# Graph attention layer: first group normed by VectorE, weight scale in two steps, new order ahead of a loop of five rounds and behind it

### What is the reference?

```python
h = maximum(layernorm(x, eps=1e-05), 0.0)          # x: 64 graphs x 128 nodes x 384
q = heads(h @ Wq + bq); k = heads(h @ Wk + bk); v = heads(h @ Wv + bv)   # 6 heads of 64
scores = einsum('bhqd,bhkd->bhqk', q, k) / sqrt(64)
probs = softmax(scores + where(adj, 0.0, -9e15)[:, None])
ctx = einsum('bhqk,bhkd->bhqd', probs, v)
y = x + ctx @ Wf + bf
```

### What was edited?

The turns (the tables of numbers) are rewritten for groups 0 to 4 and for the groups behind the loop. The loop makes five rounds (groups 4 to 13) in place of three (4 to 9), so that only groups 14 and 15 are written out behind it. In group 0 the shift goes away; VectorE subtracts the mean and multiplies by the inverse deviation, and Relu moves behind the turn into the high and the low half. The scale of the weights loses its bounding step: TensorE multiplies by 1/1024 and adds a tiny number with one more small matmul. The first stretch of `keep_busy` has 11 matmuls in place of 15.

```diff
-SCALE_STEPS = 3
+SCALE_STEPS = 2
...
     0: {
-        "statistics": (38370, 38440, 38470, 38500), "project_qk": (-69816, -69815, -69814, 39310, 39320, 39330),
+        "statistics": (38370, 38430, 38470, 38480), "project_qk": (39310, 39310, 39310, 39310, 39320, 39350),
...
-        "transpose_second": (39590, 39600, 39610, 39620), "project_bias": (39360,),
+        "transpose_second": (39590, 39600, 39610, 39620), "project_bias": (39370,),
...
-        "bias_sum": (39340, 39350), "keep_busy": (39170, 39200, 39210), "turn_first": (39190, 39220, 39250, 39280),
-        "first_q": (39230, 39260, 39290, 39300), "sum_rows": (39180, 39240, 39270, 39340),
-        "reduce_first_rows": (38390, 38400, 38420), "reduce_rows": (38570, 38610, 38780), "reduce_bias": (38430,),
-        "scale": (38450, 38600, 38650, 38850), "scale_bias": (38670, 38800), "score_unscale": (38770,),
+        "bias_sum": (39320, 39370), "keep_busy": (39170, 39210, 39220), "turn_first": (39190, 39200, 39230, 39250),
+        "first_q": (39260, 39270, 39290, 39300), "sum_rows": (39180, 39240, 39280, 39340),
+        "reduce_first_rows": (38400, 38410, 38420), "reduce_rows": (38550, 38620, 38800), "reduce_bias": (38380,),
+        "scale": (38460, 38610, 38690, 38860), "scale_bias": (38540, 38780), "score_unscale": (38810,),
...
-        "first_shift": (38410, 38510, 38560, 38580), "normalize_first": (38560, 38610, 38630, 38640),
+        "normalize_first": (38440, 38490, 38560, 38570), "first_hi": (38630, 38640, 38660, 38670),
...
-LOOP, REPS = 4, 3
+LOOP, REPS = 4, 5
...
-KEEP_BUSY = (15, 4, 3)
+KEEP_BUSY = (11, 4, 3)
...
-            def normalize_first(group, b, i):
-                at = slice(b, b + 1)
-                act.wait_ge(shift_ready, min(b, len(first_parts) - 1) + 1)
-                nc.scalar.activation(h_sb[:, b, :], x_sb[0][:, b, :], ACT.Relu, bias=shift_by[0][:, at],
-                                     scale=rstd[0][:, at]).then_inc(h_ready, 1)
...
                 nc.scalar.activation(ht_parts[0][:, b, 0:C, :].rearrange("p s n -> p (s n)"), first_turned(b),
-                                     ACT.Copy).then_inc(first_hi_ready, 1)
+                                     ACT.Relu).then_inc(first_hi_ready, 1)
...
                 dve.wait_ge(rows_summed, n + 1)
-                nc.vector.tensor_scalar(w_bound[:, at], row_sum(n), TINY, 1.0 / ROWS_MOST, ALU.max, ALU.mult)\
-                    .then_inc(scale_step, 1)
+                nc.vector.tensor_scalar(w_unscale[:, at].bitcast(I32), row_sum(n).bitcast(I32), EXPONENT_BITS,
+                                        None, ALU.bitwise_and).then_inc(scale_step, 1)
                 dve.wait_ge(scale_step, before + 1)
-                nc.vector.tensor_scalar(w_unscale[:, at].bitcast(I32), w_bound[:, at].bitcast(I32), EXPONENT_BITS,
-                                        None, ALU.bitwise_and).then_inc(scale_step, 1)
-                dve.wait_ge(scale_step, before + 2)
                 nc.vector.reciprocal(w_scale[:, at], w_unscale[:, at]).then_inc(scale_step, 1)
...
-            def first_shift(group, n, i):
-                dve.wait_ge(rstd_ready, n + 1)
-                shift_graphs(0, first_parts[n])
+            def normalize_first(group, b, i):
+                at = slice(b, b + 1)
+                dve.wait_ge(rstd_ready, b + 1)
+                nc.vector.tensor_scalar(h_sb[:, b, :], x_sb[0][:, b, :], moments[0][:, b, 0:1], rstd[0][:, at],
+                                        ALU.subtract, ALU.mult).then_inc(first_h_ready, 1)
...
-                nc.vector.tensor_tensor(lo, first_turned(b), hi, ALU.subtract).then_inc(first_h_split, 1)
+                nc.vector.scalar_tensor_tensor(out=lo, in0=first_turned(b), scalar=0.0, in1=hi, op0=ALU.max,
+                                               op1=ALU.subtract).then_inc(first_h_split, 1)
...
+                nc.tensor.matmul(row_sum(n), parts_of_one[:], tiny[:], start=True, stop=False)
+                if n < 2:
+                    nc.tensor.matmul(row_sum(n), parts_of_one[:], bias_rows[:, n:n + 1], start=False, stop=False)
                 for c in range(C):
-                    last = nc.tensor.matmul(row_sum(n), ones[:], w_rows[:, n, c:c + 1], start=c == 0,
-                                            stop=n >= 2 and c == C - 1)
-                if n < 2:
-                    last = nc.tensor.matmul(row_sum(n), ones[:], bias_rows[:, n:n + 1], start=False, stop=True)
+                    last = nc.tensor.matmul(row_sum(n), parts_of_one[:], w_rows[:, n, c:c + 1], start=False,
+                                            stop=c == C - 1)
                 last.then_inc(rows_summed, 1)
```

More of the change, by code:

```diff
@@ L44 @@
 TURNS = {
-    "load": (-18036, -16566, -10822, -10793), "load_mask": (-20759,), "statistics": (-16803, -14830, -9605, -8910),
+    "load": (-18036, -16566, -10822, -10793), "load_mask": (-19990,), "statistics": (-16803, -14830, -9605, -8910),
     "aggregate": (-8706,), "inverse_deviation": (-8491,), "shift": (-7118,),
@@ L73 @@
[L73 to L78, removed]
@@ L109 @@
-    2: {
[L110 to L124, removed]
-    },
@@ new lines @@
+        "qk_hi": (38770, 38780, 38800, 38810, 38850, 38860), "qk_lo": (38790, 38830, 38840, 38850, 38870, 38880),
+        "project_v": (39330, 39360, 39380, 39400), "values_hi": (38870, 38880, 38890, 38970),
+        "values_lo": (38900, 38910, 38920, 39020), "additive_mask": (38820,),
+        "residual": (39410, 39420, 39430, 39440), "scores": (39390, 39450),
+        "mask_scores": (38930, 38950, 39110, 39120), "largest_score": (38940, 38970, 39140, 39150),
+        "exponentials": (38990, 39030, 39190, 39200), "probs_hi": (39060, 39090, 39230, 39270),
@@ new lines @@
+        "probs_lo": (39500, 39510, 39570, 39580), "transpose_probs": (39630, 39640, 39670, 39680),
+        "weigh_values": (39500, 39520, 39590, 39620), "normalize_ctx": (39190, 39300, 39320, 39380),
+        "ctx_hi": (39220, 39340, 39440, 39450), "ctx_lo": (39560, 39650, 39680, 39690),
+        "transpose_ctx": (39700, 39710, 39740, 39750), "project_out": (39640, 39650, 39700, 39730),
+        "finish": (39420, 39470, 39530, 39570), "store": (39760, 39780, 39830, 39850), "output_bias": (38890,),
@@ new lines @@
+        "transpose_second": (39590, 39600, 39610, 39620), "project_bias": (39370,),
+        "weight_scaled": (38920, 38920, 38920, 38920, 38920, 38920, 38920, 38920, 38920, 38920, 38940, 38950),
+        "bias_sum": (39320, 39370), "keep_busy": (39170, 39210, 39220), "turn_first": (39190, 39200, 39230, 39250),
+        "first_q": (39260, 39270, 39290, 39300), "sum_rows": (39180, 39240, 39280, 39340),
+        "reduce_first_rows": (38400, 38410, 38420), "reduce_rows": (38550, 38620, 38800), "reduce_bias": (38380,),
@@ new lines @@
+        "scale": (38460, 38610, 38690, 38860), "scale_bias": (38540, 38780), "score_unscale": (38810,),
+        "output_unscale": (39390,),
+        "weight_hi": (38610, 38620, 38650, 38680, 38690, 38730, 38740, 38750, 38760, 38900, 38910, 39250),
+        "weight_rest": (38500, 38580, 38590, 38700, 38720, 38730, 38740, 38760, 38770, 38500, 38500, 38500),
+        "weight_lo": (39590, 39590, 39590, 39590, 39590, 39590, 39590, 39590, 39590, 39590, 39600, 39630),
+        "first_moments": (38390, 38450, 38510, 38520), "first_inverse": (39280, 39290, 39300, 39310),
@@ new lines @@
+        "normalize_first": (38440, 38490, 38560, 38570), "first_hi": (38630, 38640, 38660, 38670),
+        "first_lo": (38530, 38600, 38630, 38640), "bias_term": (38700, 38710, 38720), "set_ones": (39330, 39340),
+    },
+    1: {
+        "statistics": (28650, 28660, 28670, 28680), "aggregate": (28710,), "inverse_deviation": (29350,),
+        "shift": (28750,), "normalize": (28790, 28820, 28830, 28840), "normed_lo": (29360, 29380, 29390, 29400),
+        "project_qk": (29410, 29420, 29430, 29440, 29470, 29480), "qk_hi": (29040, 29050, 29070, 29100, 29170, 29180),
+        "qk_lo": (29060, 29070, 29090, 29100, 29160, 29170), "project_v": (29460, 29490, 29530, 29540),
+        "values_hi": (29160, 29240, 29280, 29290), "values_lo": (29180, 29230, 29240, 29250),
+        "additive_mask": (29050,), "residual": (29450, 29460, 29470, 29480), "scores": (29510, 29550),
+        "mask_scores": (29200, 29210, 29330, 29340), "largest_score": (29220, 29260, 29430, 29440),
+        "exponentials": (29300, 29330, 29470, 29480), "probs_hi": (29320, 29360, 29490, 29520),
+        "probs_lo": (29620, 29640, 29730, 29740), "transpose_probs": (29690, 29730, 29790, 29800),
+        "weigh_values": (29660, 29720, 29760, 29810), "normalize_ctx": (29460, 29550, 29630, 29720),
+        "ctx_hi": (29510, 29600, 29740, 29750), "ctx_lo": (29750, 29800, 29840, 29850),
+        "transpose_ctx": (29810, 29820, 29880, 29900), "project_out": (29820, 29830, 29890, 29900),
+        "finish": (29760, 29770, 29820, 29910), "store": (29890, 29970, 29980, 30015),
+    },
@@ new lines @@
+    2: {
```

(145 more changed lines are left out.)

131 lines of the change are left out of this document (removed).

### Where does the old version spend its time?

The page is one execution under the profiler, slowest core; times in us unless marked ns, Lnnn a source line. Parts: engine busy times, 40 slices in busy tenths (PEclk is TensorE's granted clock), DMA queues, the critical chain, the costliest instruction groups (busy, mean ns, idle before and its releaser), DMA issues.

```text
span 473.5 us, 12912 instructions
## 1 busy us (share of the span) xinstructions
PE 461.8 (98%) x4457; PEld 273.0 (58%) x4457; DVE 369.9 (78%) x746; ACT 366.1 (77%) x820; POOL 303.6 (64%) x307
## 2 busy tenths in 40 slices
PE   7989999999999999999999999999999999999996
PEld 3645556556465565746556475665646556464763
DVE  5988979868888696886869688695987788687954
ACT  4879898876887887877788787788878877876950
POOL 3376767777678565767756576765667577533852
PEclk9999999999999999999999999999999999999999
DMA  8153959989979797896959679694969979776995
GB/s 302 61 118 90 162 112 169 187 182 215 187 138 225 118 194 175 184 199 124 215 123 213 155 156 214 130 213 80 217 147 164 239 120 163 184 108 150 150 192 162
DMA packets 219615, 78.56 MB, mean 166 GB/s; under 512 B 199472, under 2 KB 219568, under 8 KB 219568
## 3 DMA queue, kind: packets, MB, share of 16 engines
q1 hardware_dynamic: 209200, 65.63, 71.0%
q10 hardware_dynamic: 10368, 12.33, 9.6%
HBM read 16.19 MB, written 12.58 MB: 61 GB/s over the span
## 4 chain that ended last, share of the span: by engine, by line
PE 80%; DVE 6%; SPq 5%; issue 2%; POOL 2%; DMA 2%; ACT 2%; ACTq 0%; POOLq 0%; DVEq 0%
PE ps_proj L995 23%; PE ps_proj L997 22%; PE ps_proj L996 22%; PE ps_scores L1060 7%; SPq L565 2%; PE ps_ctx L995 2%; SPq L557 2%; PE ps_ctx L996 2%; PE ps_ctx L997 2%; PE ps_proj L1123 1%; DMA ht_parts<-h_pairs 1%; DMA ct_parts<-ctx_parts 1%; DVE shift_by L820 1%; POOL probs_parts L637 1%; DVE stats L807 1%
## 5 line engine op out<-in xcount | busy, mean ns | idle before, releaser
L637 POOL TENSOR_TENSOR probs_parts<-probs,probs_parts 128x768 f16<-128x768 f32 x64 | 105.3, 1646 | 35.2 <-ACT probs_parts L751 35.0
L736 ACT ACTIVATE probs<-masked,neg_max 128x128 f32<-128x128 f32 x384 | 118.5, 389 | 8.0 <-DVE neg_max L867 6.7
L995 PE MATMUL ps_proj<-ht_parts,w_hi 128*128 128x512 f16 (+1 forms) x309 | 109.8, 361 | 1.7 <-DVE qkt_lo L839 0.8
L996 PE MATMUL ps_proj<-ht_parts,w_hi 128*128 128x512 f16 (+1 forms) x309 | 109.7, 360 | 0.0
L997 PE MATMUL ps_proj<-ht_parts,w_lo 128*128 128x512 f16 (+1 forms) x309 | 109.7, 360 | 0.0
L720 ACT ACTIVATE qkt_hi<-ps_proj,bias_qk 128x512 f16<-128x512 f32 x94 | 63.6, 680 | 40.5 <-PE ps_proj L997 39.9
L643 POOL TENSOR_TENSOR ctx_parts<-ctx_sb,ctx_parts 128x384 f16<-128x384 f32 x62 | 56.9, 918 | 52.1 <-ACT ctx_parts L757 51.9
L839 DVE SCALAR_TENSOR_TENSOR qkt_lo<-ps_proj,bias_qk,qkt_hi 128x512 f16<-128x512 f32 x94 | 68.7, 740 | 22.0 <-ACT qkt_hi L720 22.0
L858 DVE SCALAR_TENSOR_TENSOR masked<-ps_scores,score_unscale,mask 128x384 f32<-128x384 f32 x128 | 72.5, 609 | 8.4 <-PE ps_scores L1060 8.4
L622 POOL TENSOR_TENSOR h_pairs<-h_sb,h_pairs 128x384 f16<-128x384 f32 x60 | 54.5, 917 | 37.6 <-ACT h_sb L711 37.5
L632 POOL TENSOR_TENSOR x_bf<-x_sb,b_out 128x384 f32<-128x384 f32 x64 | 63.1, 999 | 5.2 <-DVE y_sb L890 3.9
(11 more groups left out here) (102 smaller groups left out, 918.5 us busy)
## 6 DMA issues: line engine op xcount, KB each, us to landing
y<-y_sb SPq DMA_DIRECT2D x64, 192.0 KB, 2.6
x_sb<-in_x ACTq DMA_DIRECT2D x56, 192.0 KB, 3.2
x_sb<-in_x SPq DMA_DIRECT2D x8, 192.0 KB, 5.6
pt_parts<-probs_parts SPq DMA_TRANSPOSE x64, 4.0
ct_parts<-ctx_parts SPq DMA_TRANSPOSE x62, 3.0
adj_sb<-in_adj ACTq DMA_DIRECT2D x14, 64.0 KB, 2.8
w_raw<-in_Wk SPq DMA_DIRECT2D x1, 576.0 KB, 6.2
w_raw<-in_Wv SPq DMA_DIRECT2D x1, 576.0 KB, 7.3
```

The costliest lines, as they stand in the source:

```text
L637: nc.gpsimd.tensor_tensor(probs_parts[b][:, 1, :], probs[b % 2][:], probs_parts[b][:, 0, :], ALU.subtract).then_inc(probs_split, 1)
L736: last = nc.scalar.activation(probs[b % 2][:, u * N:(u + 1) * N], masked[b % 2][:, u, :], ACT.Exp, bias=neg_max[b % 2][:, u:u + 1])
L995: nc.tensor.matmul(to, a_hi, b_hi, start=first, stop=False)
L996: nc.tensor.matmul(to, a_hi, b_lo, start=False, stop=False)
```

### How fast was the old version?

| what | value |
|---|---|
| time, median of 3 (lowest to highest) | 475.55 us (475.0 to 476.55) |
| span of the profiled execution | 473.5 us |
| TensorE (PE) busy | 461.8 us, 98% |
| VectorE (DVE) busy | 369.9 us, 78% |
| ScalarE (ACT) busy | 366.1 us, 77% |
| GpSimd (POOL) busy | 303.6 us, 64% |
| granted TensorE clock | 1.000 throughout |

### What did the forecast say?

TensorE was taken to bound the middle at 28 us a group, VectorE's queue to set the head's pace. 475.55 - 0.6 (head) - 0.2 (order) - 0.5 (behind the loop) = 474.2 us, range 472.3 to 476.6 us.

### Did it help?

Change in run time: -0.49%.

| what | before | after |
|---|---|---|
| time, median (lowest to highest) | 476.55 us (475.0 to 477.92), 7 runs | 473.04 us (471.87 to 476.15), 7 runs |
| ratio to before, 95% interval | | 0.9951 (0.9932 to 0.997) |
| span of the profiled execution | 473.5 us | 472.5 us (its own time 474.22 us) |
| PE, DVE, ACT, POOL busy | 461.8, 369.9, 366.1, 303.6 us | 460.1, 364.0, 363.4, 303.4 us |

The change makes the kernel faster by 0.5% (0.3 to 0.7%), about 2.3 us. The two medians lie 3.5 us apart, more than the interval of the ratio allows; executions of one kernel spread over 3 to 4 us. The text goes by the ratio, here and in the experiments. The profiled execution is one of the longer ones of its kernel, so its span shows only 1.0 us of it.

What follows compares the result with a forecast made beforehand.

Steps and rivals of the forecast that it cites:

- The pace of the loop: In the loop: its body is not rewritten, so two more rounds cost the same 28 us a group; no time given.
- The fillers: In the head: eleven fillers end 1.55 us earlier, at about 6.0 us, so VectorE's gap of about 1.0 us goes.
- The functions: VectorE's queue in the head: scale steps and shifts save 1.3 us, four norms cost about 1.7 us; adds 0.4 us.
- The order: In the head: the norm no longer waits for ScalarE, so VectorE's order follows the weights more closely; gain 0.2 us.
- Behind the loop: Behind the loop: TensorE idles 0.75 us in one stretch; the new order may win back about 0.5 us.
- The strongest way to the other side: Head: four turns precede the first projection, TensorE starts late, norms push VectorE's queue by 1.7 us; time about 477.2 us.

### Why was the prediction right in its direction and its time, and wrong in its terms?

The main cause of the measured gain of 2.3 us (ratio 0.9951) is the new order of the operations ahead of the loop, of all groups there together. With everything new ahead of the loop (order, norm and scale functions, fillers) and the old order behind it, the kernel took 472.37 us against 475.99 (ratio 0.993, 3.3 us). Of these three parts only the order is needed: with the old functions under the new order it took 473.55 us (ratio 0.9954), as good as the whole change, and with the old 15 fillers 472.87 us (0.9952); with the new functions under the old order it took 476.62 us (1.0023). TensorE's listed waits between 20 and 140 us fell from 2.5 to 0.6 us in the traces. The first scores of the loop came 3.6 us earlier in the two profiled executions, and 1.9 us earlier than in another execution that had the old part ahead of the loop.

- The pace of the loop. I said that 28 us a group stay, in the loop and nearly so behind it, and gave the two more rounds no time. Right: from the first scores of group 4 to those of group 13 it is 251.8 us in both kernels. I also said that the loop body is not rewritten; one turn of it is (the load of a mask), and the pace stayed.
- The fillers. I said that 11 filler matmuls in place of 15 close a gap of 1.0 us on VectorE. This step failed. With 15 fillers back in the changed kernel it took 472.87 us, ratio 0.9952 against 0.9951, and VectorE did not wait for the sum, as a norm stands ahead of the scale in its queue. The gap was real in the one trace that I read, but it came from fillers that ran at 1.2 GHz until 6.7 us; in another trace of the same 15 fillers the step to 2.4 GHz came at 4.3 us, and the sum was done in time. "TensorE: Matmul & The Clock Gate" of the Trainium skill, section "Wait — 56ns, not 53.3ns?", gives 426.7 ns and about 216 ns for 512 columns at the two clocks; the traces agree with 0.43 and 0.21 us.
- The functions. I estimated four norms at 1.7 us together, less 1.3 us for what goes, so 0.4 us of cost. The norm was well sized (0.46 us each, 0.4 from start to start). Under the old order the new functions cost 1.1 us (476.62 us, ratio 1.0023), and there norms stand ahead of a row maximum that TensorE waits for (1.0 us, where the kernel before has no such wait); under the new order they cost nothing measurable. The step that failed is the adding up of lengths: what the norms cost depends on what stands behind them.
- The order. I gave it 0.2 us, on the ground that the norm no longer waits for ScalarE. That is the term that was mis-sized, and its ground was wrong too: with the functions and fillers at about zero it carries the 3.3 us, and it carries them as well with the norms back on ScalarE (473.55 us). A queue that is full to 28 us still leaves open in which order its results come. I read no wait of TensorE between 20 and 140 us, and those 2.5 us were there in the trace.
- Behind the loop. I gave the new order there a gain of 0.5 us for the 0.75 us of idle time in one stretch. This step failed, probably in sign: old part ahead and new order behind gave 1.0021 (0.9996 to 1.0047), and the whole change is 0.2% above the kernel with the old order behind. Both differences are about 1 us and neither is clear by itself. The stretch from 394 to 422 us did fill, but the idle time moved to 450 to 462 us (3.05 us): from 394 us to the end TensorE idles for 7.2 us with the new order and for 7.3 us with the old one. In the profiled execution its clock then stood at 0.78 of full speed in the last stretch. How much of the 1 us is the clock is open.
- The strongest way to the other side, four turns ahead of the first projection and a fuller VectorE. TensorE did start its projection later (12.25 us in place of 11.09), but at 24.7 us both kernels had put about the same number of columns through TensorE (fillers left out). Against the execution of the old part whose fillers sped up early, which started the projection at 10.23 us, the changed kernel is then 0.4 us behind. The time of 472.37 us shows that more is won back.

The sum came out well (a gain of 1.3 us forecast, 2.3 measured) by luck, because two errors have opposite signs: 2.5 us too little ahead of the loop and 1.5 us too much hope behind it.

What stays open is which single moves in the order carry the 3.3 us. Most of it is made between 25 and 60 us: counted in columns put through TensorE, at 2.4 GHz, the changed kernel is 1.1 us ahead of the execution of the old part with the early fillers at 30 us, 2.2 us at 60 us and 1.9 us at 120 us. Moving two operations of VectorE in the old order, so that TensorE's two waits near 25 and 28 us shrank from 1.5 to 0.3 us, brought group 0's scores 1.0 us forward and the loop's not at all (476.02 us, ratio 1.0014). The new order for group 0 alone, with the old one for the others, took 491.47 us. So the groups' orders have to fit each other; which of the others matter for group 0 stays open.

### What carries over to other kernels?

Where static queues interleave several groups, list the critical engine's waits over the whole stretch before the steady state, and price a new order by them, not by the length of a helper's queue. Removing a wait counts only if the next group's inputs come earlier too: check at a mark where all work ahead is the same. A gap read beside start-up matmuls should be seen in a second trace before it enters a sum, as their clock differs from execution to execution. The mark differs as well, here by 1.7 us with the same operations ahead of it, so the size of a gain comes from the times.

### What did the runs show of the hardware?

The step of TensorE from 1.2 to 2.4 GHz came at 4.3 us in one execution and at about 6.7 us in another, with the same fillers from 1.75 us on; with 15 fillers under the old order and the new functions it had not come by 7.3 us (weight loads still 0.43 us apart). The same 15 fillers took 5.81 us in the second of these executions and 4.73 us in the first, 1.1 us less.

A small operation of VectorE can take six times as long beside GpSimd. The shift of group 1 (128x4) in the kernel before, with GpSimd's sums of the bias terms next to it:

```profile
21.56 2.07 POOL L658 TENSOR_TENSOR bias_terms<-bias_terms 128x384 f32<-128x384 f32 x2
```

```profile
21.62 0.94 DVE L820 SCALAR_TENSOR_TENSOR shift_by<-moments,rstd 128x4 f32<-128x4 f32 x1 [0.38 <-POOL rstd L608]
```

The same operation in the kernel after, where GpSimd has one of those sums earlier and one later and is idle from 20.5 to 22.1 us:

```profile
20.52 0.16 DVE L750 SCALAR_TENSOR_TENSOR shift_by<-moments,rstd 128x4 f32<-128x4 f32 x1 [0.39 <-POOL rstd L540]
```

It is the order that does it: the operation takes 0.94 or 0.95 us in every trace with the old order of group 0, and 0.16 us in every trace with the new one, with the old functions too. This alone is 0.8 us of VectorE's queue; what it gives of the time was not measured. In the kernel before the first of GpSimd's two sums ends near 22.6 us, where the shift ends too. "Trainium Architecture — The Big Picture" of the Trainium skill, section "What this means for kernel authors", says that VectorE and GpSimd contend for a shared pair of ports under an exclusive lock. By that rule an operation of VectorE waits for the one of GpSimd that holds it; the rows agree, with 0.94 against 0.16 us.
